# Step orders by class of phase, separate copies of K, V and Q, and another spread of the context products, in an eight-core chain of seven attention layers

## The diff under test

The loop over phases is written as fourteen classes of phase (up to phase 2, 7, 11, 14, 19, 22, 30, 35, 38, 43, 46, 51, 54 and the rest), and each has an order of its own on TensorE, VectorE, ScalarE and GpSimd. `copy_rows` becomes `copy_k`, `copy_v` and `copy_q`, placed one by one. `CTX_STEPS_OF` spreads the same 18 context steps over other phases: phase 4 has one and phase 5 two, and of the four steps in phases 19, 22 and 24, those of 22 go to 20 and 21. In phases 11 to 13 and 51 to 55 the copy of the turned attention goes from ScalarE to VectorE. The steps themselves are unaltered. Only classes of which the text speaks are shown.

```diff
--- before
+++ after
-CTX_STEPS_OF = {3: 2, 4: 2, 5: 1, 6: 1, 7: 2, 8: 2, 9: 2, 10: 2, 19: 1, 22: 2, 24: 1}
+CTX_STEPS_OF = {3: 2, 4: 1, 5: 2, 6: 1, 7: 2, 8: 2, 9: 2, 10: 2, 19: 1, 20: 1, 21: 1, 24: 1}
...
 # GpSimd, in "for j in LOOPED"
+                    elif j < 14:
+                        inverse_root(pre, pre_norm)
+                        expand(j + EXPAND)
+                        attention_bias(j)
+                        mlp_bias(out_n)
+                        inverse_root(out_n, mlp_norm)
...
+                    elif j < 46:
+                        inverse_root(pre, pre_norm)
+                        expand(j + EXPAND)
+                        if exists(mlp_n) and layer_of(mlp_n) in MLP_POST_NORM:
+                            inverse_root(mlp_n, mlp_post_norm)
+                        attention_bias(j)
+                        if exists(mlp_n) and layer_of(mlp_n) in MLP_POST_NORM:
+                            mlp_post_norm_end(mlp_n)
...
 # ScalarE
-                def copy_rows(n):
-
-                    c, layer = n % RING, layer_of(n)
+                def row_copy(n, dst, cols, bias):
+
+                    if bias is None:
+                        return nc.scalar.copy(dst, ps_wide[:, cols])
+                    return nc.scalar.activation(dst, ps_wide[:, cols], ACT.Identity, bias=vec(bias))
+
+                def copy_k(n):
                     act.wait_ge(qkv_ready.sem, qkv_ready.at(n))
-                    biases = QK_BIAS.get(layer, (None, None))
-
-                    def copy(dst, src, bias):
-                        if bias is None:
-                            return nc.scalar.copy(dst, src)
-                        return nc.scalar.activation(dst, src, ACT.Identity, bias=vec(bias))
-
-                    if layer in SELF:
-                        copy(k_self[:, c, :], ps_wide[:, K_COLS], biases[1]).then_inc(k_row_ready.sem, 1)
-                        if n == 0:
-                            act.wait_ge(self_sides, N_SIDES)
-                        if exists(n - RING):
-                            act.wait_ge(pv_ready.sem, pv_ready.at(n - RING))
-                        for e in range(2):
-                            ins = nc.scalar.copy(heads_of(own_v(c), e), by_head(ps_wide[64 * e:64 * e + 64, V_COLS]))
-                        ins.then_inc(self_v_ready.sem, 1)
-                    copy(q_rows[:, c, :], ps_wide[:, Q_COLS], biases[0]).then_inc(q_row_ready.sem, 1)
+                    bias = QK_BIAS.get(layer_of(n), (None, None))[1]
+                    row_copy(n, k_self[:, n % RING, :], K_COLS, bias).then_inc(k_row_ready.sem, 1)
+
+                def copy_v(n):
+                    act.wait_ge(qkv_ready.sem, qkv_ready.at(n))
+                    if n == 0:
+                        act.wait_ge(self_sides, N_SIDES)
+                    if exists(n - RING):
+                        act.wait_ge(pv_ready.sem, pv_ready.at(n - RING))
+                    for e in range(2):
+                        ins = nc.scalar.copy(heads_of(own_v(n % RING), e), by_head(ps_wide[64 * e:64 * e + 64, V_COLS]))
+                    ins.then_inc(self_v_ready.sem, 1)
+
+                def copy_q(n):
+                    act.wait_ge(qkv_ready.sem, qkv_ready.at(n))
+                    bias = QK_BIAS.get(layer_of(n), (None, None))[0]
+                    row_copy(n, q_rows[:, n % RING, :], Q_COLS, bias).then_inc(q_row_ready.sem, 1)
 
...
+                    elif j < 11:
+                        copy_attention(j + OUT)
+                        copy_turned(j)
+                        exps(j - 1, 1)
                         for i in ctx_steps_of(j)[:-1]:
                             if not ctx_roped(i):
                                 copy_ctx(i)
+                        copy_q(j + QKV)
+                        exps(j, 0)
                         for i in ctx_steps_of(j)[-1:]:
                             if not ctx_roped(i):
                                 copy_ctx(i)
+                    elif j < 14:
+                        copy_turned(j)
+                        exps(j - 1, 1)
+                        gelus(j + MLP_UP)
+                        copy_q(j + QKV)
+                        exps(j, 0)
+                    elif j < 19:
+                        copy_attention(j + OUT)
+                        copy_turned(j)
+                        exps(j - 1, 1)
+                        gelus(j + MLP_UP)
+                        exps(j, 0)
...
+                    elif j < 30:
+                        copy_attention(j + OUT)
+                        exps(j - 1, 1)
+                        copy_turned(j)
+                        for i in ctx_steps_of(j)[:-1]:
+                            if not ctx_roped(i):
+                                copy_ctx(i)
+                        exps(j, 0)
+                        for i in ctx_steps_of(j)[-1:]:
+                            if not ctx_roped(i):
+                                copy_ctx(i)
+                        copy_v(j + QKV)
+                        copy_k(j + QKV)
+                        copy_q(j + QKV)
...
+                    elif j < 46:
+                        copy_attention(j + OUT)
+                        exps(j - 1, 1)
+                        copy_turned(j)
+                        exps(j, 0)
+                        copy_k(j + QKV)
+                        copy_v(j + QKV)
+                        copy_q(j + QKV)
+                    elif j < 51:
+                        copy_attention(j + OUT)
+                        exps(j - 1, 1)
+                        copy_turned(j)
+                        exps(j, 0)
+                        copy_q(j + QKV)
+                    elif j < 54:
+                        copy_turned(j)
+                        exps(j - 1, 1)
+                        gelus(j + MLP_UP)
+                        copy_q(j + QKV)
+                        exps(j, 0)
+                    else:
+                        copy_turned(j)
+                        exps(j - 1, 1)
+                        gelus(j + MLP_UP)
+                        exps(j, 0)
 
...
 # TensorE
+                    elif j < 11:
+                        turns(j)
+                        scores(j)
+                        turn_attention(j + OUT)
+                        transposes(j - 1, 1)
+                        project(j + OUT)
+                        for i in ctx_steps_of(j)[:-1]:
+                            make_ctx(i)
+                        values(j + VALUES)
+                        pe.wait_ge(turned_copied, phases_with_h_turns(j))
+                        qkv(j + QKV)
+                        transposes(j, 0)
+                        for i in ctx_steps_of(j)[-1:]:
+                            make_ctx(i)
...
 # VectorE
+                def copy_attention(n):
+                    dve.wait_ge(attn_turned.sem, attn_turned.at(n))
+                    v.tensor_copy(attn_t[:, n % 2, :], ps_hidden[:, 0:P]).then_inc(attn_turned_copied.sem, 1)
+
...
+                    elif j < 14:
+                        pre_norm_begin(pre)
+                        if has_mlp(mlp_n):
+                            mlp_residual(mlp_n)
+                        copy_attention(j + OUT)
+                        maximum(j, 0)
+                        maximum(j, 1)
+                        shift(j, 0)
+                        shift(j, 1)
+                        residual(out_n)
+                        mlp_norm_begin(out_n)
+                        normalise(j + VALUES)
+                        pre_norm_end(pre)
+                        mlp_norm_end(out_n)
...
```

More of the change, by code:

```diff
@@ L542, in _ @@
+                        attention_bias(j)
+                        for i in ctx_steps_of(j):
+                            if CTX_STEPS[i][0] == ROTATED:
+                                add_rotated(i)
+                    elif j < 30:
+                        expand(j + EXPAND)
                         if exists(out_n) and layer_of(out_n) in POST_NORM:
                             inverse_root(out_n, post_norm)
-                        if exists(j):
-                            attention_bias(j)
+                        attention_bias(j)
+                        for i in ctx_steps_of(j):
+                            if CTX_STEPS[i][0] == ROTATED:
+                                add_rotated(i)
+                    elif j < 35:
+                        expand(j + EXPAND)
+                        attention_bias(j)
+                        inverse_root(out_n, post_norm)
@@ L718, in _ @@
                 for j in LOOPED:
[L719 to L751, removed]
-                                copy_ctx(i)
-                        if exists(j):
-                            exps(j, 0)
-                    elif exists(j + QKV) and layer_of(j + QKV) in SELF:
-                        if exists(j + OUT):
-                            copy_attention(j + OUT)
+                    if j < 2:
                         if exists(j - 1):
@@ L764, in _ @@
                                 copy_ctx(i)
[L765 to L768 removed]
```

(177 more changed lines are left out.)

510 lines of the change are left out of this document (252 added, 258 removed).

## The computation

```
block 0: self attention (causal), cross attention, MLP 128 -> 512 -> 128; LayerNorm ahead of each
block 1: cross attention with rotary positions; RMSNorm ahead of it
block 2: self attention (causal and key mask), cross attention, MLP; LayerNorm behind each residual
block 3: self attention, cross attention, MLP; LayerNorm ahead of each
attention: softmax(q @ k.T / sqrt(8)) @ v, then @ w_out, + bias, + x
MLP:       gelu(h @ w1 + b1) @ w2 + b2, + x
```

## The kernel as it stood

| what | value |
|---|---|
| time, median of 3 | 334.46 us |
| profiled execution, its own time | 334.03 us |
| its span, slowest core (core 6) | 332.2 us |
| spans of the eight cores | 330.8 to 332.2 us |
| TensorE busy | 296.7 us, 89% |
| VectorE busy | 258.9 us, 78% |
| ScalarE busy | 226.6 us, 68% |
| GpSimd busy | 175.1 us, 53% |
| granted TensorE clock, mean of a core | 0.995 to 1.000 |
| ScalarE table loads | 22 of 28.2 us and 21 of 26.9 us |

### Profiler output for the unedited kernel

The page is one execution under the profiler, slowest core; times in us unless marked ns, Lnnn a source line. Parts: engine busy times, 40 slices in busy tenths (PEclk is TensorE's granted clock), DMA queues, the critical chain, the costliest instruction groups (busy, mean ns, idle before and its releaser), DMA issues.

```text
span 332.2 us, 16926 instructions; the slowest of 8 cores (330.8 to 332.2 us)
## 1 busy us (share of the span) xinstructions
PE 296.7 (89%) x7242; PEld 224.0 (67%) x7242; DVE 258.9 (78%) x713; ACT 226.6 (68%) x528; POOL 175.1 (53%) x347
## 2 busy tenths in 40 slices
PE   7899999988999998989998888999989999898876
PEld 7676665657777776656766566776677766677765
DVE  3568888768889989956888897887787899987742
ACT  2455455779999984465554447999998554598962
POOL 2778356526456456031355357888876665455131
PEclk9999999999999999999999999999999999999979
DMA  5521020320000000000000000000000000000000
GB/s 126 193 89 40 18 52 6 124 68 2 4 2 3 5 2 4 4 2 5 4 3 4 5 4 3 2 4 2 3 5 5 2 5 4 2 12 18 13 10 24
DMA packets 4825, 7.32 MB, mean 22 GB/s; under 512 B 1040, under 2 KB 3856, under 8 KB 4752
## 3 DMA queue, kind: packets, MB, share of 16 engines
q1 hardware_dynamic: 3888, 6.03, 6.1%
q10 hardware_dynamic: 864, 0.21, 0.3%
HBM read 5.72 MB, written 0.52 MB: 19 GB/s over the span
## 4 chain that ended last, share of the span: by engine, by line
PE 48%; ACT 27%; DVE 14%; issue 5%; POOL 2%; DVEq 1%; DMA 1%; POOLq 0%; ACTq 0%
PE ps_scores_t L974 10%; PE ps_back L913 7%; ACT L714 5%; ACT L700 5%; ACT probs L714 5%; ACT gelu L700 5%; PE ps_scores L838 5%; PE ps_back L855 3%; DVE shifted L1329 3%; DVE row_max L1324 3%; PE ps_hidden L964 3%; PE ps_wide L1033 3%; PE ps_hidden L955 2%; PE ps_hidden L987 2%; PE ps_hidden L876 2%
## 5 line engine op out<-in xcount | busy, mean ns | idle before, releaser
L714 ACT ACTIVATE probs<-ps_scores_t 128x512 f32<-128x512 f32 x112 | 66.9, 598 | 50.4 <-PE ps_scores_t L974 50.0
L1324 DVE TENSOR_REDUCE row_max<-ps_scores 128x8 f32<-128x512 f32 x112 | 71.9, 678 | 15.7 <-PE ps_scores L838 15.7
L1329 DVE TENSOR_TENSOR shifted<-ps_scores,row_max 128x512 f32<-128x512 f32 x112 | 76.4, 696 | 0.0
L974 PE MATMUL ps_scores_t<-ident,shifted 128*128 128x128 f32 x448 | 71.0, 281 | 6.0 <-ACT probs L714 3.5
L974 PEld LDWEIGHTS ps_scores_t<-ident,shifted 128*128 128x128 f32 x448 | 49.1, 141 | 10.4 <-issue 5.2
L517 POOL TENSOR_TENSOR k_slots<-k_self,slot_mask 128x512 f32<-128x512 f32 x24 | 25.0, 1041 | 33.6 <-ACT k_self L664 27.2
L838 PE MATMUL ps_scores<-k_slots,q_rows 32*32 32x256 f32 x1792 | 42.5, 386 | 0.2
L517 POOL TENSOR_TENSOR k_slots<-k_ctx,slot_mask 128x512 f32<-128x512 f32 x32 | 33.3, 1041 | 0.0
L477 POOL TENSOR_TENSOR x_bias<-x,rows 128x128 f32<-128x128 f32 x64 | 28.9, 459 | 6.3 <-DVE x L1367 6.3
L654 ACT COPY attn_t<-ps_hidden 128x128 f32<-128x128 f32 x55 | 14.6, 265 | 22.3 <-PE ps_hidden L987 22.3
L987 PEld LDWEIGHTS ps_hidden<-ident,attn 128*128 128x128 f32 x55 | 7.6, 138 | 31.7 <-issue 16.5
(11 more groups left out here) (126 smaller groups left out, 582.7 us busy)
## 6 DMA issues: line engine op xcount, KB each, us to landing
w_mlp<-in_w_mlp SPq DMA_DIRECT2D x3, 512.0 KB, 4.1
rows<-in_rows SPq DMA_DIRECT2D x1, 960.0 KB, 5.7
w_qo<-in_w_qo SPq DMA_DIRECT2D x7, 128.0 KB, 2.1
ctx_t<-in_ctx SPq DMA_DIRECT2D x1, 512.0 KB, 8.4
w_ctx<-in_w_ctx SPq DMA_DIRECT2D x1, 512.0 KB, 9.2
out<-x SPq DMA_DIRECT2D x8, 64.0 KB, 1.6
w_self<-in_w_self SPq DMA_DIRECT2D x3, 128.0 KB, 3.3
x<-in_x SPq DMA_DIRECT2D x1, 384.0 KB, 6.1
```

Source lines behind the costliest of these rows:

```text
L714: nc.scalar.activation(probs[:, 4 * u:4 * u + 4, :], ps_scores_t[:, :] .rearrange("p (h t) -> p h t", t=P), ACT.Exp, scale=SCALE).then_inc ...
L974: ins = nc.tensor.transpose(ps_scores_t[:, q * P:(q + 1) * P], shifted[:, n % 2, u, q * P:(q + 1) * P], ident[:, :])
L1324: v.tensor_reduce(row_max[:, HALF_HEADS * u:HALF_HEADS * (u + 1)].rearrange("p (g s) -> p g s", s=SLOTS), half(ps_scores, u), AX_X, ALU.ma ...
L1329: v.tensor_tensor(shifted[:, n % 2, u, :].rearrange("p (g s k) -> p g s k", s=SLOTS, k=LEN), half(ps_scores, u), row_max[:, HALF_HEADS * u ...
```

## A guess before measuring

TensorE was taken to bound most of the kernel, ScalarE the first MLP phases. Copies moved off ScalarE (1.5 us) and new orders (6.0 us) gave 7.5 us: 334.5 - 7.5 = 327.0 us, range 318 to 336 us.

## Timing with the edit

The edit saved 1.2% of the run time.

The changed kernel takes 330.91 us (median of 4, 330.83 to 330.98) against 334.53 us before (median of 4): a ratio of 0.9883, 95% interval 0.9856 to 0.9911, so 3.6 us or 1.2% faster. The profiled execution took 330.97 us with a span of 329.2 us, the cores 326.7 to 329.2 us.

The account below looks back on a forecast made before the run.

Parts of the forecast that it names:

- TensorE bounds most of the kernel, and the rest is waits of queues in program order.: Whole kernel: TensorE busy 296.75 of 332.20 us; 30.0 us of idle before the tail, spread thinly, from engines running in program order.
- ScalarE is the bound in the first MLP phases, and eight attention copies taken off it give 1.5 us.: Phases 11 to 13 and 51 to 55: eight copies of 265 ns moved to VectorE, 2.1 us, counted as 1.5 us.
- The new orders recover about a fifth of 30 us of idle time, 6.0 us.: TensorE's idle time before the tail: new orders, placed by class, recover about a fifth of 30.0 us, 6.0 us.
- It ends slower if the new places make as many waits as they close.: All 56 phases: 0.15 us more in each is 8.4 us, giving 343 us; chance of slower by over 1% 0.15.
- the 1% forecast as most likely: Whole kernel: faster by over 1%, chance 0.66, against 0.19 for within 1% and 0.15 for slower by over 1%.

## Looking back

### Why the prediction was right in its direction and twice too large

The main cause of the 3.6 us (334.5 to 330.9 us, 1.2%) is that a few steps left places where another engine waited for them. Three such moves took 1.6, 1.7 and 1.4 us out of the phases where they were made, and one new order on GpSimd gave 1.9 us back. The figures are phase lengths of the traces, mean of eight cores, and the whole difference by them is 3.9 us; a phase is one turn of the pipelined loop:

- **Context steps, about 1.6 us, shown.** Two products for the context's keys stood in phase 22 and went to two phases of their own, 20 and 21, where they cost nothing (10.6 us for the two phases with or without them). Phases 22 and 23 fell from 9.49 to 7.93 us. With the old list put back alone the kernel took 332.45 us instead of 330.91, and phases 22 to 29 took 1.84 us more: in the new order both products stand ahead of the values and share a PSUM bank, so the second waits 0.68 us for ScalarE's copy of the first and then takes its own 1.1 us. In the kernel before, the second stood at the phase's end without that wait; there its own 1.1 us would be most of the 1.6 us, and the rest is not split. The other 0.9 us that phases 24 to 29 gained are not split either.
- **GpSimd's order in phases 35 to 42, shown.** With GpSimd's old loop alone put back these phases took 3.2 us more. In it GpSimd first idles 0.53 us for the pre-norm's input, computes its inverse root, and only then starts the key expansion (1.04 us, a unit's keys times a mask, 128x512), which stands ahead of the MLP norm's root for which VectorE, and behind it TensorE, wait: 0.75 instead of 0.36 us and 1.40 instead of 0.66 us. The new loop starts the expansion at once. The phases gained 1.7 us net: without GpSimd's part the other engines' new orders make them 1.5 us longer (51.8 to 53.2 us); which of them does so was not tried. That run took 332.30 us in all. In phases 2 to 6 GpSimd's new loop is likewise worth 1.3 us, and the other orders take it away again (27.8 us before, 28.0 us after).
- **The end of the pre-norm on VectorE in phases 46 to 50, 1.2 of 1.4 us, shown.** It stood between two softmax shifts and was stretched from 0.34 to 0.71 us in three phases, beside a GpSimd step. Moved alone in the old kernel it took these phases from 20.41 to 19.21 us, and the kernel to 333.87 us. It is not the only way to that gain: put back between the shifts in the changed kernel, where GpSimd's steps stand elsewhere, it is mostly not stretched and costs these phases 0.4 us (the kernel took 331.80 us).
- **Given back, 1.9 us in phases 30 to 34, shown.** GpSimd starts the 1.04 us expansion right after the post-norm's root, and VectorE's normalisation, which waited for that root, starts 0.07 us later and takes 1.05 instead of 0.47 us. That is 0.58 us in each of four phases. With the attention bias put between the two these phases became 2.3 us shorter and the kernel took 328.72 us.
- The 0.6 us of phases 14 to 21 and the rest of 43 to 55 are not split further.

The points of the prediction:

**"TensorE bounds most of the kernel, and the rest is waits of queues in program order."** Right: its busy time went from 296.7 to 296.1 us, and most of what moved was idle time, 35.5 to 33.1 us.

**"ScalarE is the bound in the first MLP phases, and eight attention copies taken off it give 1.5 us."** Wrong. In the phases whose copy moved the GELUs start 5.93 and 6.03 us apart as before, and with the copies alone put back on ScalarE the kernel took 330.99 us against 330.91 us, two times whose ranges overlap. The copies filled the time in which TensorE makes four transposes (0.64 us) between two exponentials; without them ScalarE waits for the transposes, and the two exponentials start 1.41 us apart either way. The chain of waits named ScalarE, since it was hardly ever idle, but a second path of the same length ran beside it. Put back, the copies lengthened phases 14 to 21 by 0.5 us and shortened 46 to 55 by 0.7 us, so three of them may have given part of the 0.8 us that they are long; this was not tried apart.

**"The new orders recover about a fifth of 30 us of idle time, 6.0 us."** This term was mis-sized, and is the step that failed most: with the 1.5 us gone, about 3.6 us is what the orders gave, an eighth. The fifth rested on no wait in particular. The steps named above could have been looked up one by one in the trace of before, though not the waits that the new orders make together.

**"It ends slower if the new places make as many waits as they close."** They made one that was found, in phases 30 to 34. It was foreseeable from durations before, where the same normalisation took 0.47 us with the attention bias (0.45 us) beside it, the expansion 1.04 us, and the pre-norm's end 0.71 us beside the expansion.

The time, 330.9 us, lies inside the range of 318 to 336 us; the forecast of 327.0 us was 3.9 us low. That the time lies in the range says little, as the range also holds the old time of 334.5 us; that 1.2% is over the 1% forecast as most likely was close.

### What to carry to other kernels

In a software pipeline whose engines are all over half busy, do not price a reorder by a share of the idle time: list the waits it touches, and for each find the second path behind it, for a step taken off a never-idle engine gives nothing if another engine is ready no earlier. After a short step on GpSimd whose result VectorE waits for, put a short step and not a long one, if VectorE's step is on the path. Let a long step whose input is there fill the time in which a short one would wait. Mark each phase by one recurring instruction and compare the lengths between runs, over groups wide enough that the mark's own move in the phase cancels.

### What the runs showed of the hardware

Some VectorE steps on SBUF tiles are held up by a GpSimd step that has started before them. The normalisation of a 128x128 float32 tile took 0.346 us alone, 0.47 us behind a bias addition (0.45 us), and 1.05 us behind the expansion (1.04 us), and each held-up one ended some 0.08 us after GpSimd's step. Where GpSimd's addition started 0.16 us after VectorE's step, VectorE's took its 0.28 us as without it. The rotary sum, with two SBUF inputs, went from 0.29 to 0.57 us in the same way. Not every step from SBUF is held up: the norm's statistics, with one SBUF input, kept their 0.28 us beside the expansion (in the changed kernel at 240.54 us, the expansion running from 240.25 us). The softmax shift, which reads PSUM and the row maxima, kept its 0.68 us beside it too. The Trainium skill, SBUF — State Buffer, "Who interferes with whom", says that VectorE and GpSimd share one pair of SBUF ports as an exclusive lock, that VectorE contends for it in a two-port mode or with two SBUF inputs, and that whoever issues first has it for the whole instruction; the trace agrees, at 1.05 against 0.346 us where GpSimd's step started first.

A stretched step is not a loss by itself: in phases 7 to 10 the pre-norm's end fell from 0.91 to 0.35 us and the phases kept their 24.5 us.
